# Recurrence and latent attention: fp16 parts for the state history, other phases, two score banks

### What is the reference?

```python
# D = 512, T = 512 steps, 4 sequences; one core sees one sequence
def cell(h, x):                                   # GRU, 512 steps one after the other
    i_r, i_z, i_n = split(x @ W_ih + b_ih, 3)
    h_r, h_z, h_n = split(h @ W_hh + b_hh, 3)
    r, z = sigmoid(i_r + h_r), sigmoid(i_z + h_z)
    n = tanh(i_n + r * h_n)
    return (1 - z) * n + z * h

s = scan(cell, cond, x)                           # states of all steps
q = rmsnorm(s @ w_q_a, q_a_ln) @ w_q_b            # latent of 384, 16 heads of 128 + 64
c_kv, k_pe = split(s @ w_kv_a)                    # latent of 128, rotary key of 64
k_nope, v = split(rmsnorm(c_kv, kv_a_ln) @ w_kv_b)
p = softmax(causal(concat(q_nope, rope(q_pe)) @ concat(k_nope, rope(k_pe)).T / sqrt(192)))
x = x + (p @ v) @ w_out
x = x + ffn(block_attention_and_layernorm(x))     # ternary weights, silu gate; the last stage
```

### Which lines change?

The history `hist` holds a high and a low fp16 part of each state, copied from `h_parts`, and waits for the low part. `w_qa` and `w_kva` are loaded into memory that is free early, and split into fp16 parts in steps 15 to 30; a latent product takes three fp16 products. The latents of a tile take three steps on TensorE, not five, and 11 steps in all, not 13, so the units start 12 steps behind the tile. For the tile before the last, `project_rope` goes from phase 0 to 2 and `rotate` from phase 1 to 3. For the last tile the scores go in turn to two banks, a unit's scores and exponent stand in its own turn of the loop rather than in the next one, and VectorE rotates before and normalises behind the output parts.

```diff
-FIRST_UNIT = 14
+FIRST_UNIT = 12
 ...
-          "last": dict(project_rope=0, project=2, copy_q=2, rotate=1, scores_latent=4, scores_rope=5, row_max=5,
+          "last": dict(project_rope=2, project=2, copy_q=2, rotate=3, scores_latent=4, scores_rope=5, row_max=5,
                        exponent=6, normalise=6, turn_probs=8, copy_probs=8, values=11, copy_o=11, output=13)}
 ...
-WARM_DRAIN = (2, 4, 8)
+WARM_DRAIN = (4, 8)
 ...
-    hist = sb("hist", [P, C, T])
+    hist = sb("hist", [P, 2, C, T], F16)
 ...
+    def score_bank(g):
+
+        return n_bank if g > FIRST[-1] and (g - FIRST[-1]) % 2 else s_bank
 ...
-    LATENTS = 14
+    LATENTS = 12
+    LAT_W_STEP = 15
 ...
 # TensorE
                 for c in range(C):
-                    mm = pe.matmul(q_bank[:, m * P:m * P + width], w_qa[:, c, m * P:m * P + P],
-                                   hist[:, c, start:start + width], start=(c == 0), stop=(c == C - 1))
+                    for n, (w, part) in enumerate(PRODUCTS):
+                        mm = pe.matmul(q_bank[:, m * P:m * P + width], w_qa[:, w, c, m * P:m * P + P],
+                                       hist[:, 1 - part, c, start:start + width], start=(c == 0 and n == 0),
+                                       stop=(c == C - 1 and n == 2))
 ...
 # scores_latent
-                if g > 0:
-
+                if g > FIRST[-1]:
+
+                    pe.wait_ge(exp_done, g - 1)
+                elif g > 0:
                     pe.wait_ge(exp_done, g)
 ...
-                if r in (1, 2, 3):
-                    latent_q(q, r - 1)
-                elif r in (4, 5):
-                    latent_kv(q, r - 4)
-                elif r == 7:
+                if r == 1:
+                    latent_q(q, 0)
+                    latent_q(q, 1)
+                elif r == 2:
+                    latent_q(q, 2)
+                    latent_kv(q, 0)
+                elif r == 3:
+                    latent_kv(q, 1)
+                elif r == 5:
                     spread_keys(q)
 ...
-            for v in range(FIRST[-1], NU + 3):
-                if FIRST[-1] <= v - 1 < NU:
-                    scores_latent(v - 1)
-                    scores_rope(v - 1)
-                if FIRST[-1] <= v - 2 < NU:
-                    turn_probs(v - 2)
+            for v in range(FIRST[-1], NU + 2):
                 if v < NU:
                     if rope_leads(v):
                         project_rope(v)
                     project(v)
-                if FIRST[-1] <= v - 2 < NU:
+                if FIRST[-1] <= v - 2:
+                    turn_probs(v - 2)
+                if FIRST[-1] <= v - 3:
+                    output(v - 3)
+                if v < NU:
+                    scores_latent(v)
+                    scores_rope(v)
+                if FIRST[-1] <= v - 2:
                     values(v - 2)
-                if FIRST[-1] <= v - 3 < NU:
-                    output(v - 3)
-                if v >= NU:
-                    warm(WARM_DRAIN[v - NU])
+            warm(WARM_DRAIN[0])
+            output(NU - 1)
+            warm(WARM_DRAIN[1])
 ...
 # ScalarE
-                act.activation(hist[:, :, t], h_full[:, :, 4], ACT.Copy, scale=1.0 / UP).then_inc(h_kept, 1)
+                act.wait_ge(h_low, t + 2)
+                act.activation(hist[:, :, :, t].rearrange("p s c -> p c s"), h_parts[:, :, 4:6], ACT.Copy
+                               ).then_inc(h_kept, 1)
 ...
+            def split_latent_weights(i):
+
+                c = i % C
+                act.wait_ge(ld_lat_w[i // C], 16)
+                if i < C:
+                    act.activation(w_qa[:, 0, c], qa_raw[:, c], ACT.Copy, scale=UP).then_inc(lat_w_high, 1)
+                else:
+                    act.activation(w_kva[:, 0, c], kva_raw[:, c], ACT.Copy, scale=UP).then_inc(lat_w_high, 1)
 ...
             for v in range(FIRST[-1], NU + 2):
+                if v < NU:
+                    copy_q(v)
                 if FIRST[-1] <= v - 2:
                     copy_probs(v - 2)
-                if FIRST[-1] <= v - 1 < NU:
-                    exponent(v - 1)
                 if v < NU:
-                    copy_q(v)
+                    exponent(v)
                 if FIRST[-1] <= v - 2:
                     output_high(v - 2)
 ...
 # VectorE
             for v in range(FIRST[-1], NU + 2):
-                if FIRST[-1] <= v - 1 < NU:
-                    row_max(v - 1)
                 if v < NU:
                     rotate(v)
-                if FIRST[-1] <= v - 1 < NU:
-                    normalise(v - 1)
+                    row_max(v)
                 if FIRST[-1] <= v - 2:
                     copy_o(v - 2)
+                if v < NU:
+                    normalise(v)
```

More of the change, by code:

```diff
@@ L202, in recurrence_and_attention @@
     lat_raw = x_t[:, 3].rearrange("p (m n) -> p m n", m=QC + 1)
-    w_qa = sb("w_qa", [P, C, QL])
-    w_kva = sb("w_kva", [P, C, 2 * P])
+    w_qa = sb("w_qa", [P, 2, C, QL], F16)
+    w_kva = sb("w_kva", [P, 2, C, 2 * P], F16)
+    qa_raw = wvo_mem[:, 3 * C * D:3 * C * D + C * QL].rearrange("p (c n) -> p c n", c=C)
+    kva_raw = wqk_mem[:, 12 * QL:12 * QL + C * 2 * P].rearrange("p (c n) -> p c n", c=C)
     rope = sb("rope", [P, T])
@@ L233, in recurrence_and_attention @@
     ld_att = sem("ld_att")
+    ld_lat_w = [sem("ld_w_qa"), sem("ld_w_kva")]
+    lat_w_high, lat_w_out = sem("lat_w_high"), sem("lat_w_out")
     ld_fold = [sem("ld_fold0"), sem("ld_fold1")]
@@ L300, in vector_has_work @@
             return True
-        return latent_at(t)[1] in (3, 5, 8, 9, 11, 12)
+        return latent_at(t)[1] in (2, 3, 6, 7, 9, 10)
     TERN_AT = [t for t in range(LIMIT_STEP + 2, T) if not vector_has_work(t)][:2 * NPIECE + 1]
@@ L318, in recurrence_and_attention @@
     N_CONST = 4
-    N_ATT = 10
+    N_ATT = 8
     with nc.Block() as block:
@@ L342, in _ @@
             sp.dma_start(x_t[:, :, P:], a["x_t"][:, :, P:]).then_inc(ld_x[1], 16)
-            for dst, src in ((w_qa, "w_qa"), (w_kva, "w_kva"), (rope, "rope"), (rope_q, "rope_q"), (dup, "dup"),
+            sp.dma_start(qa_raw, a["w_qa"]).then_inc(ld_lat_w[0], 16)
+            sp.wait_ge(w_split[2], C)
+            sp.dma_start(kva_raw, a["w_kva"]).then_inc(ld_lat_w[1], 16)
+            for dst, src in ((rope, "rope"), (rope_q, "rope_q"), (dup, "dup"),
                              (ident_bf, "ident_bf"), (causal, "causal"), (ln_q, "ln_q"), (ln_kv, "ln_kv"),
@@ L448, in latent_q @@
                         pe.wait_ge(ld_att, 16 * N_ATT)
+                        pe.wait_ge(lat_w_out, 2 * C)
                     else:
@@ L461, in latent_kv @@
                 for c in range(C):
-                    mm = pe.matmul(rope_bank[:, i * P:i * P + width], w_kva[:, c, i * P:i * P + P],
-                                   hist[:, c, start:start + width], start=(c == 0), stop=(c == C - 1))
+                    for n, (w, part) in enumerate(PRODUCTS):
+                        mm = pe.matmul(rope_bank[:, i * P:i * P + width], w_kva[:, w, c, i * P:i * P + P],
+                                       hist[:, 1 - part, c, start:start + width], start=(c == 0 and n == 0),
+                                       stop=(c == C - 1 and n == 2))
                 if i == 1:
@@ L545, in scores_latent @@
                 pe.wait_ge(q_copied, g + 1)
-                if g > 0:
+                if g > FIRST[-1]:
+                    pe.wait_ge(exp_done, g - 1)
+                elif g > 0:
                     pe.wait_ge(exp_done, g)
-                pe.matmul(s_bank[:, 0:end], q_t[:, g % 2], kv_t[:, 0:end], start=True, stop=False,
+                pe.matmul(score_bank(g)[:, 0:end], q_t[:, g % 2], kv_t[:, 0:end], start=True, stop=False,
                           skip_group_check=True)
@@ L556, in scores_rope @@
                 pe.wait_ge(rot_done, g + 1)
-                pe.matmul(s_bank[:, start:end], ident_bf[:], causal[:, mask:mask + width], start=False, stop=False,
+                pe.matmul(score_bank(g)[:, start:end], ident_bf[:], causal[:, mask:mask + width], start=False, stop=False,
                           skip_group_check=True)
-                pe.matmul(s_bank[:, 0:end], q_rot[:, g % 2], k_rot[:, 0:end], start=False, stop=True,
+                pe.matmul(score_bank(g)[:, 0:end], q_rot[:, g % 2], k_rot[:, 0:end], start=False, stop=True,
                           skip_group_check=True).then_inc(s_mm, 1)
@@ L622, in between @@
                 q, r = latent_at(t)
-                if r in (1, 2, 3):
-                    latent_q(q, r - 1)
-                elif r in (4, 5):
-                    latent_kv(q, r - 4)
-                elif r == 7:
+                if r == 1:
[7 more added lines that the diff above has]
+                elif r == 5:
                     spread_keys(q)
-                elif r == 8:
+                elif r == 6:
                     square_sums(q)
+                elif r == 9:
+                    spread_rms(q)
                 elif r == 11:
-                    spread_rms(q)
```

(59 more changed lines are left out.)

### What did one profiled run look like?

The page is one execution under the profiler, slowest core; times in us unless marked ns, Lnnn a source line. Parts: engine busy times, 40 slices in busy tenths (PEclk is TensorE's granted clock), DMA queues, the critical chain, the costliest instruction groups (busy, mean ns, idle before and its releaser), DMA issues. The chain is left out here.

```text
span 1585.5 us, 88863 instructions; the slowest of 8 cores (1578.4 to 1585.5 us)
## 1 busy us (share of the span) xinstructions
PE 1495.0 (94%) x38561; PEld 1172.5 (74%) x38561; DVE 1060.8 (67%) x5526; ACT 737.4 (47%) x4203; POOL 85.4 (5%) x159
## 2 busy tenths in 40 slices
PE   4999999999999999999999999999999999999998
PEld 4788666666778887777777777777777787777677
DVE  3555667778777767877787877666667666665533
ACT  3555556544444444444444444444444444444322
POOL 0000000001000001011111010000000000000000
PEclk9999999999999999999999999999999999999989
DMA  9211333412100001111111110000000000001300
GB/s 274 85 48 51 109 103 116 119 30 83 50 14 4 5 24 34 34 44 44 34 43 44 34 43 20 4 4 4 4 4 4 4 4 4 4 4 31 133 1 14
DMA packets 20935, 67.80 MB, mean 43 GB/s; under 512 B 4928, under 2 KB 7744, under 8 KB 20032
## 3 DMA queue, kind: packets, MB, share of 16 engines
q0 software_dynamic: 9984, 31.47, 6.7%
q1 hardware_dynamic: 10560, 30.65, 6.2%
HBM read 55.29 MB, written 6.82 MB: 39 GB/s over the span
## 5 line engine op out<-in xcount | busy, mean ns | idle before, releaser
L431 PEld LDWEIGHTS bank<-h_parts,late 128*128 128x128 f16 x8192 | 433.3, 96 | 118.2 <-issue 102.1
L431 PE MATMUL bank<-h_parts,late 128*128 128x2 f16 x8192 | 478.6, 165 | 1.2
L434 PE MATMUL bank<-h_parts,late 128*128 128x4 f16 x8192 | 471.9, 165 | 1.1 <-issue 1.1
L434 PEld LDWEIGHTS bank<-h_parts,late 128*128 128x128 f16 x8192 | 438.7, 96 | 1.2 <-issue 1.2
L740 ACT ACTIVATE n_coef<-pre 128x4 f32<-128x4 f32 x512 | 106.9, 209 | 582.8 <-DVE pre L938 582.8
L416 PE MATMUL bank<-late,h_parts 128*2 128x256 f16 x8192 | 314.5, 272 | 56.3 <-DVE h_parts L958 50.7
L944 DVE STREAM_TRANSPOSE turn<-bank 128x128 f32<-128x128 f32 x512 | 162.2, 317 | 245.0 <-PE bank L423 240.5
L423 PE MATMUL bank<-late,h_parts 128*2 128x256 f16 x8192 | 315.9, 273 | 0.0
L416 PEld LDWEIGHTS bank<-late,h_parts 128*2 128x2 f16 x8192 | 150.3, 81 | 187.5 <-DVE h_parts L958 160.0
L423 PEld LDWEIGHTS bank<-late,h_parts 128*2 128x2 f16 x8192 | 195.3, 84 | 30.9
L958 DVE TENSOR_TENSOR_SCAN h_parts<-h_coef,bank 128x32 f16<-128x32 f32 x512 | 113.0, 221 | 127.9 <-ACT bank L744 127.9
(11 more groups left out here) (176 smaller groups left out, 1765.4 us busy)
## 6 DMA issues: line engine op xcount, KB each, us to landing
raw<-in_ffn POOLq DMA_DIRECT2D x96, 256.0 KB, 3.1
fold_in<-in_fold SPq DMA_DIRECT2D x16, 576.0 KB, 4.5
late<-tern_scratch SPq DMA_DIRECT2D x3, 2048.0 KB, 16.4
wqk_mem<-in_w_hh SPq DMA_DIRECT2D x4, 768.0 KB, 13.1
wvo_mem<-in_w_ih SPq DMA_DIRECT2D x4, 768.0 KB, 17.7
tern_scratch<-abs_out POOLq DMA_DIRECT2D x24, 128.0 KB, 3.0
tern_scratch<-tern_piece POOLq DMA_DIRECT2D x24, 128.0 KB, 2.8
w_rope_in<-in_w_rope SPq DMA_DIRECT2D x8, 192.0 KB, 5.0
```

The costliest lines, as they stand in the source:

```text
L431: pe.matmul(n_terms[:, m, 1:5:2], w_low[:, c, RZ + m * P:RZ + m * P + P], h_parts[:, c, 6:7].to_broadcast([P, 2]), start=(m == 0 and c == ...
L434: mm = pe.matmul(n_terms[:, m, 1:5].rearrange("p (i s) -> p i s", i=2), w_high[:, c, RZ + m * P:RZ + m * P + P], h_parts[:, c, 4:6].unsque ...
```

### What were the times without the change?

| | before |
|---|---|
| median of 3 runs | 1604.78 us (1584.91 to 1627.59) |
| profiled execution: time | 1586.99 us |
| profiled execution: span, slowest core | 1585.5 us (cores 1578.4 to 1585.5) |
| first to last hyperbolic tangent of the steps | 37.3 to 1460.7 us |
| last tile's latents start | 1462.29 us |
| last tile's units start | 1472.29 us |
| last stage's first product | 1517.60 us |
| TensorE busy (matmul) | 1495.0 us, 94% |
| VectorE busy | 1060.8 us, 67% |
| ScalarE busy | 737.4 us, 47% |

### What was predicted before the run?

The 512 recurrence steps, about 2.70 us each, were taken to bound the kernel. About 7 us from the tile before the last, about 1 from the tail and 0 to 2 inside the recurrence: 1587 less 9 gave 1578 us, range 1567 to 1606.

### Did it help?

The kernel now needs 0.85% less time.

| | before | after |
|---|---|---|
| median | 1596.32 us (1584.91 to 1627.59, 4 runs) | 1572.86 us (1572.00 to 1573.76, 4 runs) |
| ratio | | 0.9915, 95% interval 0.9895 to 0.9934 |
| span by core, mean of 8 | 1581.3 us | 1568.7 us |
| TensorE busy (matmul) | 1495.0 us | 1482.5 us |
| ScalarE busy | 737.4 us | 759.0 us |

The ratio leaves out executions in which the cores of one die ran longer at a lower clock; the median of before still holds some, so the two medians differ by more than the ratio says. By the ratio the kernel is 0.85% faster, about 13 us; forecast were 9 us and "within 2%".

What follows compares the result with a forecast made beforehand.

Steps and rivals of the forecast that it cites:

- rotation with what it had hidden: Tile before the last: rotation two steps later saves 6.1 us over seven units; TensorE's outputs and turned probabilities give 0.8 back.
- projection: Tile before the last: rope projection's nine fp16 products move to a step with room, saving 0.26 us times seven, 1.8 us.
- latents behind the last step: Tail: 40 fp32 instructions of 4.4 us become 60 fp16 products of 1.9 us; 2.5 us less, 0.2 lost waiting.
- the last tile's order: Last tile: rotation behind normalisation makes the second and third unit wait about 0.7 us each, 1.4 us back.
- latents inside the recurrence: Recurrence steps: the 6 latent sets, with the weights' split in early steps, lie beside the loop; 0 to 2 us.
- the second score bank: Last tile's units: already bound by TensorE, so a second bank frees nothing in the middle.
- The way to the other side: Last tile's chain binds each of 8 units by 1 us, moved rotation delays its new step; 1594 us, no separate chance.

### Why was the prediction right?

The kernel became 0.85% faster (ratio 0.9915, 0.9895 to 0.9934) for two reasons. In steps 460 to 511, which serve the tile before the last, the rotation of the queries was moved out of the one step of five in which VectorE already had the split of the outputs and the normalisation, and the rope projection out of the step that had the rope scores on TensorE: with these two phases changed alone, these steps took 143.77 us in place of 151.00, 7.2 us less. That is the main cause. The second is the latents as fp16 products: with them the kernel took 2.5 us less from the last step to the last tile's units and 3.3 us less in steps 16 to 460, 1 us of which is not explained by the change. The new order of the last tile lost 0.8 us. In all the traces show 12.2 us.

The forecast of 9 us, 1578 us by its sum, came within 0.4% of the 1572.86 us measured. Its terms as gains, forecast and measured: rotation with what it had hidden, 5.3 and 5.4 us; projection, 1.8 and 1.8; latents behind the last step, 2.3 and 2.5; the last tile's order, -1.4 and -0.8; latents inside the recurrence, 1 (0 to 2) and 3.3. The main path was seen rightly; the last term was mis-sized, and the agreement of the first is in part luck.

- **Forecast: the rotation costs 0.88 us a unit where it stands and nothing two steps later; 6.1 us.** The step with the output split, normalisation and rotation fell from 3.76 to 2.81 us, by 0.95, and the step that took the rotation kept its 2.73 us. Right, though with no room to spare: the forecast set 0.83 us of idle time against 0.92 us of rotation (and took it from the step ahead; the step that got the rotation had 0.85, ahead of 1432.06 in the trace of before). It fits because the first rotation product starts 0.1 us before the end of the instruction ahead of it, and ends as the next transposes begin. With the rotation moved alone 5.4 us were won, since part comes back in the next point.
- **Forecast: TensorE's outputs and turned probabilities, hidden until now while the rotation delayed the state, come out by 0.1 us a unit.** They came out by 0.21 (2.74 to 2.95 us): TensorE had waited 0.68 us for the state behind them before, and does not wait after. The direction was right, the size half. The two errors, 0.07 us a unit too little for the rotation and 0.1 too little here, nearly cancel; that is luck.
- **Forecast: moving the projection is worth 0.26 us a unit, 1.8 us.** Measured 1.8 us (145.59 us with the rotation alone, 143.77 with both), with the step of 3.01 us falling to 2.75. The sum of these three: forecast about 7, measured 7.2.
- **Forecast: the latents behind the last step gain 2.5 us less 0.2.** Measured 2.46 us net: the products took 1.85 us in place of 4.61, and the wait for the state's low part 0.3.
- **Forecast: the latent sets inside the recurrence, and the split of their weights, lie beside the loop, 0 to 2 us.** This is the term that was mis-sized. The split does lie beside it: steps 15 to 30 take 2.86 us each, before and after. The latents did not: for a tile of 64, eight fp32 instructions put into a step held TensorE for 1.01 us, 0.1 us more than a step has room for, and such a step took 2.81 us in place of 2.70. By the medians over the cores the five tiles of 64 won 2.9 us together, while steps 128 to 192, behind the tile of 128, lost 0.55 us. Of this, 0.16 us lie in the steps with the latents, of which two now hold 24 products of 128 columns, 1.43 us on TensorE, and take 3.23 us; the rest lies in the steps behind them, and its cause stays open. The last 1 us is no gain of room on TensorE: five single steps of the kernel before (103, 113, 283, 292 and 301) took 0.24 to 0.36 us longer on every core than their like, 1.3 us together, and two others (217 and 235) do so after the change, by 0.16 us each. In each of these an instruction of VectorE starts late; why, the traces do not show, and the cause of this part stays open.
- **Forecast: the second score bank frees nothing in the middle, and the new order costs 1.4 us.** With both alone the last tile's units took 46.15 us in place of 45.32: a loss, but of 0.8 us. The forecast took 0.7 us each for the second and third unit, where the rotation now stands behind the normalisation, an estimate for which it showed no row. TensorE waited 0.27 us for the rotation at each, and 0.5 us more for the third unit's query, while the waits at the end came to 0.2 us less.
- **The way to the other side did not come.** The last tile's chain of maximum, exponent, normalisation and rotation did not bind every unit: TensorE's waits stood only at the first three units and at the end, and summed to 3.5 us where they had been 2.7.

The other reading, that the time fell because TensorE had less to do, is tempting: its busy time fell by 12.5 us, as did the mean span. With the phases alone its busy time rose by 1.2 us and 7.2 us were won; with the fp16 latents alone it fell by 9.6 us and 6.0 were won. The Trainium skill ("Trainium Kernel Development and Optimization", section "Performance Expectations") calls matmul busy time a bad metric for how close a kernel is to roofline, because matmuls are pipelined. These runs show that it does not measure a gain either: part by part the two numbers differ, and that their totals are equal is a coincidence.

### What carries over to other kernels?

In a loop with little work put between its steps, list the time of each kind of step, and compare it with the bare step (2.70 us here): what is above it shows the step and the engine that is too full. Work moved to a step with idle time on that engine took nothing there (0.95 us won in the one step, none lost in the other). When one engine's delay goes, look at what other engines had hidden behind it, since it comes out in the next step (0.21 us here). How work is dealt out over the steps can count for more than its total: on TensorE the fp16 latents of the tile of 128 took less time in all than in fp32 (3.8 us, not 5.4), but their steps got 0.16 us longer together, as two blocks of latents were put into one step. In the middle of the last tile TensorE had no wait for a second score bank to take away, and the order that came with the bank cost 0.8 us at the first units and the end; the bank was not run without that order.

### What did the runs show of the hardware?

In this loop a step's room on TensorE ends sharply: 0.90 and 0.91 us of products from fp16 parts left a step at 2.70 us; 1.01 us of fp32 products made it 2.81, 1.06 made it 2.86, and 1.43 us of fp16 products 3.23. All that went beyond 0.91 us came out whole, within 0.01 us. Sixty fp16 products of 128x128 weights by 64 columns took 1.85 us where the same latents as 40 fp32 instructions had taken 4.61 (1462.13 to 1466.74), although the split does three products for one. With twice the columns the fp32 instructions hardly took longer (eight held TensorE for 1.01 us with 64 columns and 1.06 with 128), while 24 fp16 products went from 0.91 to 1.43 us. ScalarE's write of the state history went from 0.196 us (four values a partition, fp32) to 0.235 us (eight, fp16), 20 us of busy time over 512 steps. Steps without other work stayed at 2.70 us: ScalarE still waits over 1 us in each step (550.3 us over 512 steps before the first hyperbolic tangent).
